# Blocks of 16 tokens in a selective scan: tanh a block ahead on ScalarE, B widened by DMA, the scan unrolled, one exp for two steps

### Which function is being tuned?

```python
def _L0_attn_ref(x, Wdt, bdt, WB, WC, A_log, Dp):
    dt = soft_clamp(softplus(x @ Wdt.T + bdt), 0.001, 0.1, 0.5)   # soft_clamp: a scaled and shifted tanh
    B_param, C_param = x @ WB.T, x @ WC.T
    A = -exp(soft_clamp(A_log, -5.0, 5.0, 0.5))
    dA = exp(soft_clamp(dt[..., None] * A[None, None], -8.0, 8.0, 0.5))
    dB = dt[..., None] * B_param[:, :, None, :]
    def step(h, inp):
        dAt, dBt, xt, Ct = inp
        h = dAt * h + dBt * xt[..., None]
        h_norm = sqrt(sum(h * h, axis=(1, 2), keepdims=True))
        h = h * minimum(20.0 / (h_norm + 1e-08), 1.0)
        return h, einsum('bdn,bn->bd', h, Ct) + Dp * xt
    ...                                                            # scan over the 112 tokens
x = layernorm(x + _L0_attn_ref(x, ...))
```

### What does the change do?

The scan keeps its arithmetic per step, and what surrounds it is made by blocks of 16 tokens. The argument and the tanh of the decay are one ScalarE operation, tanh(scale x dt + bias), for one state index and half of the channels at a time (256 elements, written with strides into a ring of two blocks); 32 of them, two per step, make a block, one block ahead. GpSimd and VectorE make arguments only for the first block. The exp takes two steps (1,024 elements) at once, in every second step. B is stored in pieces into zeroed images in DRAM and loaded as widened blocks; v is split block by block (GpSimd, during the scan) and loaded by blocks, two blocks ahead. All 112 steps are written out, without hardware loops. Ahead of the scan exp, ln and tanh of the softplus run by blocks, with x laid out by blocks on the host, and the order of the projections' inputs and of each engine's steps changes.

```diff
-AHEAD = 8
-LEAD = 4
-ACT_WIDENS = 2
-EARLY = 4
+BT = B * TB
+HB = TB // 2
+HP = P // CH
 EPS = 1e-5
 CLAMP = 20.0
+LIMIT = 30.0
 DT_C, DT_R = (0.1 + 0.001) / 2.0, (0.1 - 0.001) / 2.0
 
 V_PIECES = (3, 3, 2)
-COMBOS = sum(V_PIECES)
+V_FIRST = (0, 3, 6)
+X_COLS = ((0, 1), (1, 2), (2, 4), (4, 7))
+X_ROWS = ((0, 2), (2, 7))
+Z_STEPS = ((1, 4), (4, 8), (8, 12), (12, 16))
+V_STEPS = (2, 3, 4, 5, 6, 7, 8, 11)
...
+            def zero_image(k):
+                sp.dma_start(b_image[k].rearrange("q c n -> (q c n)").rearrange("(p n) -> p n", p=P),
+                             zeros[:, :].bitcast(BF16)).then_inc(b_zeroed[k], 16)
+
+            def store_b(k):
+
+                sp.wait_ge(b_zeroed[k], 16)
+                for q in range(3):
                     for c in range(CH):
-                        sp.dma_start(c_col[:, c, :], c_scratch.rearrange("n (b t) -> b n t", b=B)
-                                     [c * CB:(c + 1) * CB]).then_inc(c_loaded, 16)
-            sp.wait_ge(v_stored, 96)
-
-            def load_v(start, size, at, done=v_loaded):
-                for q, count in enumerate(V_PIECES):
-                    sp.dma_start(v_rows[3 * q * B:(3 * q + count) * B, bass.ds(at * D, size * D)],
-                                 v_scratch[0:count].rearrange("q (b t) d -> (q b) (t d)", b=B)
-                                 [:, bass.ds(start * D, size * D)]).then_inc(done, 16)
-
-            load_v(0, EARLY, 0, v_early)
-            load_v(EARLY, TB - EARLY, EARLY)
-            for c in range(CH):
-                sp.sem_inc(x1_stored[c], 16)
-
-
-            def rows_of(dram, k, c):
-                return dram[c * CB:(c + 1) * CB, bass.ds(k * TB, TB), :].rearrange("b t d -> t b d")
-
-            def load_x_rows(k):
+                        diagonal = b_image[k, q, c].rearrange("(b n) -> b n", b=CB)[:, 0:TB * P]
+                        sp.dma_start(diagonal.rearrange("b (t m) -> b t m", t=TB)[:, :, 0:N],
+                                     b_pc[:, q, CH * k + c, :]).then_inc(b_stored[k], 16)
+
+            def load_b(k):
+                sp.wait_ge(b_stored[k], 6 * 16)
                 for c in range(CH):
-
-                    sp.wait_ge(xskip_done[c], k + 1)
-                    sp.dma_start(x_blk[c], rows_of(a["x"], k, c))\
-                        .then_inc(xblk_in[c], 16)
-
-            def store_x1_rows(k):
+                    for j, count in enumerate(V_PIECES):
+                        p0 = HP * c + CB * V_FIRST[j]
+                        sp.dma_start(b_wide[c][p0:p0 + CB * count, k % 2, :],
+                                     b_image[k, 0:count, c, 0:CB * TB * P].rearrange("q (b n) -> q b n", b=CB))\
+                            .then_inc(b_loaded[k], 16)
...
+            def load_v(k):
+
+                sp.wait_ge(v_stored[k], 3 * 16)
+                for j, count in enumerate(V_PIECES):
+                    for c in range(CH):
+                        p0 = HP * c + CB * V_FIRST[j]
+                        sp.dma_start(v_rows[p0:p0 + CB * count, k % 2, :],
+                                     v_scratch[k, j, c].rearrange("(b t) d -> b (t d)", b=CB).unsqueeze(0)
+                                     .broadcast_to([count, CB, TB * D])).then_inc(v_loaded[k], 16)
...
+            for k in range(BLOCKS):
+                if k + 2 < BLOCKS:
+                    store_b(k + 2)
+                if k:
+                    store_x1(k - 1)
+                if k + 2 < BLOCKS:
+                    for q in range(3):
+                        store_v(k + 2, q)
+                    for c in range(CH):
+                        sp.wait_ge(input_done[c], (k + 1) * TB)
+                    load_v(k + 2)
+                    load_b(k + 2)
...
-            def half_of_decay_arguments(T, slot, c):
-
-                g.wait_ge(decay_turned[c], T + 1)
-                dt_col = dt_cols[:, 0, bass.ds(c * (CB * L) + T, CB, step=L)]
-                g.tensor_tensor(ring[:, slot, 0, c, :].rearrange("p (b n) -> p b n", n=N),
-                                dt_col.unsqueeze(2).broadcast_to([P, CB, N]),
-                                a_exp[:, 0, :].unsqueeze(1).broadcast_to([P, CB, N]),
-                                ALU.mult).then_inc(z_low, 1)
...
+            for T in range(L):
+                k, s = step_of(T)
+                inverse_norm(T, 0)
+                inverse_norm(T, 1)
+                if s == 0 and k:
+                    for c in range(CH):
+                        spread_scales(k - 1, c)
+                if s == 1 and k:
+                    for c in range(CH):
+                        spread_c(k, 1, c)
+                if s in V_STEPS and k + 2 < BLOCKS:
+                    split_v(k + 2, V_STEPS.index(s))
+                if s == 9 and k:
+                    inverse_deviation(k - 1)
+                if s == 10 and k + 1 < BLOCKS:
+                    for c in range(CH):
+                        spread_c(k + 1, 0, c)
+                if s in (14, 15):
+                    skip_rows(k, s - 14)
...
-            def decay_tanh(T, slot):
-
-                act.wait_ge(z_low, (T + 1) * CH)
-                act.wait_ge(z_high, T + 1)
-                act.activation(ring[:, slot], ring[:, slot], ACT.Tanh, scale=-0.5 / (8.0 + 1e-8)).then_inc(tanh_done, 1)
-
-            def decay_exp(T, slot):
-                act.wait_ge(tanh_done, T + 1)
-                act.activation(ring[:, slot], ring[:, slot], ACT.Exp, scale=16.0).then_inc(decay_done, 1)
...
+            def decay_tanh(m, i, j):
+
+                hf, n = divmod(2 * i + j, N)
+                if i == 0 and j == 0:
+                    act.wait_ge(dt_cols_done, CH * (m + 1))
+                    if m > 1:
+                        for c in range(CH):
+                            act.wait_ge(decay_turned[c], (m - 1) * TB - 1)
+                act.activation(z_of[m % 2][:, hf, n], dt_cols[:, m % 2, hf].rearrange("p c (b t) -> p (c b) t", t=TB),
+                               ACT.Tanh, bias=a_bias[:, hf, n:n + 1], scale=a_scale[:, hf, n:n + 1]).then_inc(tanh_done, 1)
+
+            def decay_exp(T, n):
+                k, s = step_of(T)
+                if k == 0:
+                    act.wait_ge(first_tanh, [s < t1 for _, t1 in Z_STEPS].index(True) + 1)
+                if k and s == 0:
+                    act.wait_ge(tanh_done, 2 * N * k)
+                part = ring[:, k % 2, s:s + n].rearrange("p t h c m -> p (t h c m)")
+                act.activation(part, part, ACT.Exp, scale=16.0).then_inc(decay_done, 1)
...
+            softplus_exp(0)
+            for k in range(1, BLOCKS):
+                softplus_exp(k)
+                softplus_log(k - 1)
+            softplus_log(BLOCKS - 1)
+            act.wait_ge(param_in, 32)
+            act.activation(a_exp[:, :, :], a_exp[:, :, :], ACT.Tanh, scale=0.5 / (5.0 + 1e-8)).then_inc(a_done, 1)
+            act.wait_ge(start_set, 1)
+            rows_tanh(0, 1)
+            act.wait_ge(a_done, 1)
+            act.activation(a_exp[:, :, :], a_exp[:, :, :], ACT.Exp, scale=10.0).then_inc(a_done, 1)
+            rows_tanh(1, 2)
+            first_block_tanh(0)
+            rows_tanh(2, BLOCKS)
+            decay_exp(1, 1)
+            decay_exp(2, 2)
+            first_block_tanh(1)
+            first_block_tanh(2)
+            act.wait_ge(a_scaled, 3)
+            for T in (-2, -1):
+                for j in range(2):
+                    decay_tanh(*tanh_of(T), j)
+
+            for T in range(L):
+                k, s = step_of(T)
+                square(T, 0)
+                if s == 0 and k:
+                    take_outputs(k - 1)
+                if tanh_of(T):
+                    decay_tanh(*tanh_of(T), 0)
+                square(T, 1)
+                if tanh_of(T):
+                    decay_tanh(*tanh_of(T), 1)
+                if T % 2 and T + 3 < L:
+                    decay_exp(T + 3, 2)
+                if T == 5:
+                    first_block_tanh(3)
...
-                    for c in range(CH):
-                        if s:
-                            output_product(T - 1, k, s - 1, c)
-                        elif not first:
-                            output_product(T - 1, k - 1, TB - 1, c)
-
-                        pe.wait_ge(h_done[c], T + 1)
-                        input_product(T + 1, s + 1, c)
-                        norm_product(T, c)
-
-                        pe.wait_ge(decayed_done[c], T + 3)
-                        turn_decay(T + 2, s + 2, c)
-                        if s == 1 and not first:
-                            row_scale_product(k, c)
...
+            for T in range(L):
+                k, s = step_of(T)
+                norm_product(T, 0)
+                if T + 1 < L:
+                    input_product(T + 1, 0)
+                if T:
+                    output_product(T - 1, 1)
+                norm_product(T, 1)
+                if T + 1 < L:
+                    input_product(T + 1, 1)
+                for c in range(CH):
+                    if T + 2 < L:
```

(310 more changed lines are left out.)

697 lines of the change are left out of this document (271 added, 426 removed).

### What does the profiler show before the change?

The page is one execution under the profiler, slowest core; times in us unless marked ns, Lnnn a source line. Parts: engine busy times, 40 slices in busy tenths (PEclk is TensorE's granted clock), DMA queues, the critical chain, the costliest instruction groups (busy, mean ns, idle before and its releaser), DMA issues. The chain is left out here.

```text
span 721.0 us, 12854 instructions
## 1 busy us (share of the span) xinstructions
PE 604.0 (84%) x3498; PEld 460.4 (64%) x3498; DVE 489.9 (68%) x1589; ACT 376.2 (52%) x1077; POOL 341.8 (47%) x646
## 2 busy tenths in 40 slices
PE   3834889999999999999936699999999999999740
PEld 2433556666666666666523589898989898988640
DVE  1799998888898888989833464646464646463446
ACT  0586777787777877787722124242424242424123
POOL 0027878888888888888820222222222222222115
PEclk9955999999999999999976799999999999999975
DMA  7157020030300203010029504030303030400003
GB/s 247 10 148 176 21 53 2 1 88 0 87 0 23 65 0 87 0 33 0 15 81 263 176 27 110 27 111 25 111 25 111 25 111 25 111 13 25 9 18 102
DMA packets 42524, 46.16 MB, mean 64 GB/s; under 512 B 8472, under 2 KB 40200, under 8 KB 41368
## 3 DMA queue, kind: packets, MB, share of 16 engines
q1 hardware_dynamic: 42504, 45.93, 23.4%
HBM read 35.54 MB, written 6.71 MB: 59 GB/s over the span
## 5 line engine op out<-in xcount | busy, mean ns | idle before, releaser
L309 POOL TENSOR_TENSOR scale<-clamped,minus_half 128x1 f32<-128x1 f32 x224 | 139.2, 622 | 53.7 <-DVE clamped L704 52.8
L1016 POOL TENSOR_TENSOR ln_rstd<-ln_var,minus_half_b 112x1 f32<-112x1 f32 x64 | 41.1, 649 | 236.8 <-DVE ln_var L1400 236.8
L545 PE MATMUL y_ps<-x_cols,turned_c 128*128 128x256 f32 x448 | 136.4, 387 | 0.5 <-POOL turned_c L324 0.2
L690 DVE SCALAR_TENSOR_TENSOR x_cols<-decayed,scale,input_ps 128x256 f32<-128x256 f32 x224 | 107.4, 480 | 34.0 <-POOL scale L309 21.4
L448 ACT ACTIVATE x_cols<-x_cols 128x256 f32<-128x256 f32 x224 | 93.3, 416 | 67.8 <-DVE x_cols L690 67.5
L536 PEld LDWEIGHTS norm_ps<-sumsq,const 128*128 128x128 f32 x448 | 67.5, 190 | 81.7 <-ACT x_cols L448 81.1
L301 POOL TENSOR_TENSOR ring<-dt_cols,a_exp 128x128 f32<-128x128 f32 x240 | 103.1, 433 | 5.2 <-ACT dt_cols L424 5.2
L536 PE MATMUL norm_ps<-sumsq,const 128*128 128x1 f32 x448 | 85.8, 261 | 20.5 <-ACT x_cols L448 9.1
L524 PE MATMUL decay_ps<-const,ring 128*128 128x128 f32 x452 | 96.1, 295 | 0.0
L698 DVE TENSOR_TENSOR decayed<-x_cols,decay_ps 128x256 f32<-128x256 f32 x224 | 93.1, 416 | 0.1
L530 PE MATMUL input_ps<-v_rows,b_wide 128*128 (+1 forms) x226 | 62.4, 276 | 11.6 <-DVE b_wide L679 11.6
(11 more groups left out here) (149 smaller groups left out, 976.1 us busy)
## 6 DMA issues: line engine op xcount, KB each, us to landing
ctx_cols<-in_ctxT SPq DMA_DIRECT2D x16, 375.0 KB
ctx_rows<-in_ctx SPq DMA_DIRECT2D x16, 375.0 KB
v_rows<-v_pieces SPq DMA_DIRECT2D x12, 384.0 KB, 5.1
all_rows<-fresh SPq DMA_DIRECT2D x16, 224.0 KB, 4.7
w<-in_L_xattn_w SPq DMA_DIRECT2D x2, 1024.0 KB, 11.7
gate_w<-in_gateT SPq DMA_DIRECT2D x1, 2048.0 KB, 18.3
x_cols<-in_xT SPq DMA_DIRECT2D x2, 896.0 KB, 8.7
turned_c<-in_x SPq DMA_DIRECT2D x1, 1792.0 KB, 14.2
```

The costliest lines, as they stand in the source:

```text
L309: g.tensor_tensor(scale[c][:, s:s + 1], clamped[c][:, :], minus_half[:, :], ALU.pow)\
L545: pe.matmul(y_ps[c][:, 0:D], turned_set[c][:, s * P:(s + 1) * P], h[c][s % 2], start=(s == 0), stop=(s == TB - 1)).then_inc(y_step[c], 1)
L690: dve.scalar_tensor_tensor(out=h[c][s % 2], in0=decayed[c][:, :], scalar=scale[c][:, (s - 1) % TB:(s - 1) % TB + 1], in1=input_ps[c][:, 0: ...
```

### How long did it take before?

| what | before |
|---|---|
| time, median of 3 runs | 723.66 us |
| profiled execution, span | 721.0 us |
| mean granted TensorE clock | 0.933 of full speed |
| stretch ahead of the scan | 0 to about 62 us |
| scan, until the last clamp of the norm | until 363.4 us |
| parts behind the scan (not changed) | 364 to 721 us |
| busy over the span: TensorE, VectorE, ScalarE, GpSimd | 604.0, 489.9, 376.2, 341.8 us |

### Did it help?

The kernel now needs 6.9% more time.

The changed kernel takes 773.01 us (median of 4 runs, 770.98 to 774.76) against 722.9 us before (median of 4 runs; with three of them it was 723.66): ratio 1.0693, 95% interval 1.0669 to 1.0716, so 50 us slower. The profiled execution took 772.79 us, its span is 770.9 us.

A forecast was written before the change was run, and what follows sets the result against it. TensorE was taken to bound the scan's steps at about 2.55 us. Start 40 + scan 291 + rest 357 = 688 us of span, plus 2.7 us outside it, gave 691 us, 8 times in 10 between 668 and 714.

The forecast's parts named there:

- a start of the scan at 40 us instead of 62: Ahead of the scan: splitting only two blocks and letting DMA widen B starts the scan at 40 us, not 62.
- 112 steps of 2.60 us: In the scan: each step takes 2.60 us instead of 2.70, so 291 us against 302.
- a rest of 357 us: Behind the scan: the remaining stretch stays at 357 us.
- a chain of transfers: Ahead of the scan: loads, stores and successive transfers remain, so the scan still starts only at an estimated 40 us.
- The 1.28 us of a table change: Ahead of the scan on ScalarE: exp and ln alternate, and each change of table may cost 1.28 us.
- the slow case: Long exp and strided tanh delay each step's square, 2.95 us a step; table changes keep start at 50; about 740 us.
- the 417 ns of the square: In the scan on ScalarE: a tanh of 256 elements was taken to cost about as much as the square, 417 ns.
- 2.18 us a step: In the scan: ScalarE needs 4.36 us per pair of steps, 2.18 per step, less than TensorE's 2.55 us.
- now and then: In the scan: the long exp of 1,024 elements, about 1.02 us, occasionally delays a square that begins the norm's chain.
- a floor of 2.55 us: In the scan: TensorE's unchanged products set the least step time, 2.70 less 0.15 us of waiting, about 2.55 us.

### Why was the prediction wrong?

It forecast 691 us, faster with a chance of 0.87; the kernel took 773.0 us. Its three terms were a start of the scan at 40 us instead of 62, 112 steps of 2.60 us, and a rest of 357 us. Of the 82 us by which it missed, the start makes about 26 (the first state operation of the scan came 3.9 us later than before, at 68.6 instead of 64.7, and not 22 earlier), a pause that it did not have 32, and the steps about 25 (2.82 us each in blocks 1 to 5, the blocks being of 16 steps).

**The main cause is a wait that the sum did not contain.** C, which the outputs are made with, reaches GpSimd by way of DRAM. GpSimd waits, ahead of its loop over the steps, for the C of blocks 2 to 6, which it first needs in step 26. SyncE issues that load only at 99.9 us, behind B, v and C of the other blocks. So GpSimd makes the scale of the norm that the next step needs only at 102.3 us, and the scan stands for 31.7 us after step 0. With the wait moved to the first use, and nothing else, the kernel took 743.6 us, 29.5 us less of the 50 that the change lost. The prediction named "a chain of transfers" and looked only at how long it would hold the start; it didn't follow which waits stand in each engine's program ahead of its first step, and where in SyncE's queue the transfer stands that they ask for.

**The start at 40 us was an estimate without a chain behind it.** It took the 22 us that VectorE was busy ahead of the scan (21.8 us from 40 to 62 us) for gone. In the changed kernel VectorE is still busy for 16.2 us of that stretch, and it isn't what the scan waits for at the end: v, the input of the state, goes through DRAM, its block 0 was loaded from 50.0 us on, and TensorE waited 16.2 us, until 68.2, for its last piece. No run changed that load, so what a shorter chain of v would give is open. A second part is shown. The 1.28 us of a table change was named as a risk and stood only in the slow case. The trace has 13 such loads: exp and log alternate, each alternation loads a table, and the log of the last block ended at 34.6 us. With the exps and logs grouped the log ended at 28.0 us, the scan started at 62.1 us, and the kernel took 764.3 us, 8.7 us less. On this the Trainium skill, ScalarE: Activation LUTs, section "What ACT_TABLE_LOAD costs", states about 1,283 ns for the load and about 1,380 ns of drain; the trace agrees on the load (1.28 us) and shows no drain (the log starts 0.02 us after the load ends and 1.32 us after the exp). The section "Table sets: the hidden batching unit" says of log and then exp that one load serves both; here every exp behind a log loaded a table, and the measurement decides. Which sets the loads chose, the trace doesn't show.

**The tanh was priced by the wrong row.** The prediction put 256 elements at the 417 ns of the square, which reads and writes neighbours, and from it ScalarE's need at 2.18 us a step. It named costlier strided writes only in its slow case of 740 us. The tanh that writes with strides of 2,048 bytes took 822 ns, 0.62 us from its start to the next. Written to neighbours it took 585 ns, and the kernel 755.2 us, 17.8 us less; that kernel leaves out the order of the decays that the steps need, so it only prices the strides. The Trainium skill, SBUF — State Buffer, section "Door 1: The DMA port swizzle", states that an access that goes to a new 16-byte line pays a penalty; the trace agrees in direction, 822 against 585 ns.

**The mechanism in the steps was right, its size was not.** That the long exp, of two steps at once, would delay a square "now and then" was seen, and taken as 0.05 us a step over a floor of 2.55 us that TensorE sets. In fact it did so in every second step: 2.59 and 3.00 us in turn, 2.82 us a step in blocks 1 to 5 against 2.65 before. With one exp per step the kernel took 756.8 us, 16.3 us less, and steps of about 2.59 us, in which ScalarE worked without a pause. So with the tanh at 0.62 us ScalarE, not TensorE, had become the engine that sets the step; in the last block, where no tanh is left, a step takes 2.48 us. The 17.8 and the 16.3 us were each measured alone, and how far they overlap was not tried.

The rest behind the scan did not change, as forecast (359 us before and after, from the last state on). With the wait moved, the softplus grouped and the exps single in one kernel the time was 716.4 us, 0.9919 of the kernel before: 56.7 us less, where the three alone sum to 54.5, so they add. Without them the change is faster, as forecast, but by about 6 us and not by 32.

### What carries over to other kernels?

Before a start is priced, list for every engine the waits that stand ahead of its first step, and the place of the transfers they ask for in the queue that issues them; a wait belongs where its data is first used. Price an operation by a row with the same strides and operands, not only the same number of elements. In a recurrence an operation that is cheaper per element but twice as long can cost more than two short ones, because the short work that starts the chain waits behind it.

### What was not expected of the hardware?

How long a DMA held SyncE, the queue that issues it, did not go by its bytes, nor by its shape. The stores of B are all alike, 4 KB in pieces of 32 bytes (shortest, median and longest ns, first and last start in us):

```profile
L187 SPq DMA_DIRECT2D b_image<-b_pc x42: 565/1886/4672, 12.5 to 303.5; - x42
```

They took about 0.6 us each from 12.5 us and again from 103.5 us on, and up to 4.67 us from 54.2 us on, directly behind the six loads of v. The stores of C took 0.4 us each at 35.7 us, and up to 4.25 us from 85.5 us on, again directly behind loads of v; a load of v itself, of 128 or 192 KB, held SyncE for 0.68 us. So it seems to depend on what was issued just before; no run changed that order.

Taking the strides away left the 256-element tanh with a scale and a bias by partition at 585 ns, against 410 ns for a square of the same size with its scale as a constant. In the kernel before, a tanh of 1,792 elements with its bias by partition took 85 ns longer than a log with a constant (1,773 against 1,688 ns), so the two operands would make nearly all of these 175 ns; that is an estimate, which no run tried.
